# A three-layer macaron block on eight cores: bias through ScalarE, in-place staging, and three groups multiplied as x lands

### What does this kernel compute?

```python
x = x + 0.5 * ffn(layernorm(x), qweight, scales, scaled_zeros, bias)
x = x + attn(layernorm(x), mask, weight, bias)
x = x + 0.5 * ffn(layernorm(x), qweight, scales, scaled_zeros, bias)
# ffn:  w = qweight * scales + scaled_zeros (groups of 128 inputs), x @ w.T + bias
# attn: w = weight, each 32x32 block multiplied by (sum of its mask > 0), x @ w.T + bias
# x is 4 x 2048 x 4096 f32, w is 4096 x 4096; the tolerance allows bf16 products
```

### What does the change do?

The bias of slabs 1 to 7 is written into the PSUM bank by ScalarE before its first matmul, which then accumulates (`start` only in slab 0); GpSimd adds the bias to R only for slab 0. Normalized pieces are written in place in xnT, transposed from there, and copied back. GpSimd normalizes nearly all pieces of layer 0 and three of four in the other layers. A third ring area exists at the start, at G 31 and 63 and throughout layer 2; elsewhere its space is mask buffers (four, three before) or weight buffers. Weight tiles 0 to 15 and 240 to 255 have two buffers (three, and six, before). Scaled zeros are loaded straight to bf16 by GpSimd's DMA, masks by the queue of SyncE. VectorE interleaves the two passes of dequantization with other work.

```diff
 def w_slot(i):
-    return i % 3 if i < 16 else (i - 16) % 6
+    return (i - 16) % 6 if 16 <= i < 240 else i % 2

-def by_act(l, k):
-    return k < (2 if l else 1)
+def ring_slot(G):
+    if G < 3:
+        return G
+    if G < 63:
+        return 2 if G == 31 else (1 - G % 2 if G < 31 else G % 2)
+    return 2 if G == 63 else (1, 0, 2)[(G - 64) % 3]
+def by_act(l, t, k):
+    return k < 1 if l else t == 7 and k < 2
+def by_pool(l, t, k):
+    return not by_act(l, t, k)
+def masks_with(G):
+    at = [k for k in range(5, 28) if k % 4]
...
+    first = 4 * n if n < 10 else 40 + 3 * (n - 10)
+    return first, first + (4 if n < 10 else 3)
...
+        def load_mask(m):
+            if m >= 4:
+                sy.wait_ge(v_mr, m - 3)
+            else:
+                sy.wait_ge(p_free, 12)
+            sy.dma_start(out=mk[m % 4][:], in_=md[:, 512 * m:512 * (m + 1)]).then_inc(s_m[m % 4], 16)
...
+        def fill_bank(l, s, t):
+            sc.wait_ge(s_b, 16 * (8 * l + s + 1))
+            sc.wait_ge(v_ev, 8 * (8 * l + s - 1) + t + 1)
+            sc.activation(ps[t][:], bias_sb[:], AF.Identity).then_inc(a_pf, 1)
...
+            for s in range(1, NS):
+                for t in range(NB):
+                    fill_bank(l, s, t)
+                    if l == 2:
+                        store(s - 1, t)
...
+        def load_zeros(l, s):
+            if l or s:
+                g.wait_ge(v_w, 16 * slab_no(l, s))
+            if l == 2 and s == 0:
+                g.wait_ge(v_wm, WTILES)
+            g.dma_start(out=Z4[:], in_=bass.AP(zd, 512 * s, [[D, 32], [0, 4], [1, 512]])).then_inc(s_Z, 16)
...
+        def group_of_ffn(G, now):
+            stat = earlier_stats(now)
+            masks = list(range(*masks_with(G))) if G < 32 else []
+            for c in range(4):
+                times_scale(G, c)
+                if c < len(stat):
+                    slab_stats(*stat[c])
+                if c:
+                    plus_zero(G, c - 1)
+                if c >= 2 and masks:
+                    sum_mask(masks.pop(0))
+            plus_zero(G, 3)
+            for m in masks:
+                sum_mask(m)
...
+        for l, s, t in earlier_stats(62):
+            slab_stats(l, s, t)
+        dequantize(64)
+        boundary(1)
...
             if g == 0 and s:
+                te.wait_ge(a_pf, 56 * l + 8 * (s - 1) + t + 1)
...
         for t in range(NB):
             block(0, t)
-            if t < 7:
+            if t < 6:
                 for k in range(4):
                     transpose_piece(0, t + 1, k)
-            block(1, t)
+            block(1, t, (0, 7) if t == 6 else None)
+            if 4 <= t < 7:
+                block(2, t - 4)
+        for t in range(3, NB):
+            block(2, t)
```

More of the change, by code:

```diff
@@ L26, with ring_before, q_uses @@
 WTILES = 256
+def ring_slot(G):
[4 more added lines that the diff above has]
+    return 2 if G == 63 else (1, 0, 2)[(G - 64) % 3]
+def ring_before(G):
+    return max([k for k in range(G) if ring_slot(k) == ring_slot(G)], default=-1)
+DQ_ORDER = ([(G, c) for G in range(30) for c in range(4)] + [(31, 0), (31, 1)]
+            + [(30, c) for c in range(4)] + [(31, 2), (31, 3)]
+            + [(G, c) for G in range(64, NGRP) for c in range(4)])
+DQ_NO = {chunk: n + 1 for n, chunk in enumerate(DQ_ORDER)}
+def q_uses(G, c):
+    return len([1 for k, d in DQ_ORDER[:DQ_NO[G, c]] if d == c and ring_slot(k) == ring_slot(G)])
 def w_slot(i):
-    return i % 3 if i < 16 else (i - 16) % 6
+    return (i - 16) % 6 if 16 <= i < 240 else i % 2
 def w_uses(i):
@@ L79, in tr_last @@
     return last[-1] if last else None
+def masks_with(G):
+    at = [k for k in range(5, 28) if k % 4]
+    if G not in at:
+        return 0, 0
+    n = at.index(G)
+    first = 4 * n if n < 10 else 40 + 3 * (n - 10)
+    return first, first + (4 if n < 10 else 3)
 def build_nc():
@@ L115, in build_nc @@
     stU.close()
[L116 to L120, removed]
+    wst = [E(nc.sbuf_tensor(f"wst{i}", [128, 512], F32)) for i in range(2)]
+    stC = ExitStack()
+    ring.append(stC.enter_context(nc.sbuf_tensor("ring2", [128, 4096], BF16)))
+    stC.close()
     stM = ExitStack()
-    mk = [stM.enter_context(nc.sbuf_tensor(f"mk{i}", [128, 512], I32)) for i in range(3)]
+    mk = [stM.enter_context(nc.sbuf_tensor(f"mk{i}", [128, 512], I32)) for i in range(4)]
     stM.close()
-    wst += [E(nc.sbuf_tensor(f"wst{i}", [128, 512], F32)) for i in range(3, 6)]
+    wst += [E(nc.sbuf_tensor(f"wst{i}", [128, 512], F32)) for i in range(2, 6)]
     ps = [E(nc.psum_tensor(f"ps{t}", [128, 512], F32)) for t in range(NB)]
@@ L129, in sem @@
         return E(nc.semaphore(name))
+    s_id = sem("idn_in")
     s_x = [[sem(f"x_in{t}_{h}") for h in range(2)] for t in range(NB)]
-    s_q = [[sem(f"q_in{r}_{c}") for c in range(4)] for r in range(2)]
+    s_q = [[sem(f"q_in{r}_{c}") for c in range(4)] for r in range(3)]
     s_S = sem("S_in")
-    s_zf = sem("zf_in")
+    s_Z = sem("Z_in")
     s_b = sem("bias_in")
-    s_m = [sem(f"mask_in{i}") for i in range(3)]
+    s_m = [sem(f"mask_in{i}") for i in range(4)]
     s_wt = [sem(f"wt_in{i}") for i in range(6)]
-    s_id = sem("idn_in")
     s_y = sem("y_out")
@@ L162, in build_nc, with piece, slab_no @@
     a_te = sem("a_piece_copied")
-    a_z = sem("a_zeros")
+    a_pf = sem("a_bias_in_bank")
     g_xn = sem("g_piece")
     g_half = sem("g_bias_halved")
-    g_b = sem("g_bias")
+    g_b = sem("g_bias_added")
     def Rap(t, c, n):
         return R[:, t * D + c:t * D + c + n]
+    def piece(t, k):
+        return xnT[:, t * D + 1024 * k:t * D + 1024 * (k + 1)]
     def chunk(G, c):
[L173 to L180, removed]
+        return ring[ring_slot(G)][:, 1024 * c:1024 * (c + 1)]
+    def slab_no(l, s):
+        return s if l == 0 else 8 + s
     def block_done(eng, l, s, t):
@@ L193, in copied @@
         else:
-            eng.wait_ge(v_te, pieces(l, t, k, lambda *a: not copied_by_act(*a)))
+            eng.wait_ge(v_te, pieces(l, t, k, copied_by_dve))
     def normalized(eng, l, t, k):
-        if by_act(l, k):
-            eng.wait_ge(a_xn, pieces(l, t, k, lambda a, b, c: by_act(a, c)))
+        if by_act(l, t, k):
+            eng.wait_ge(a_xn, pieces(l, t, k, by_act))
         else:
-            eng.wait_ge(g_xn, pieces(l, t, k, lambda a, b, c: not by_act(a, c)))
+            eng.wait_ge(g_xn, pieces(l, t, k, by_pool))
     def sync_program(sy):
@@ L211, in load_scales, with load_q @@
             sy.dma_start(out=S4[:], in_=bass.AP(sd, 512 * s, [[D, 32], [0, 4], [1, 512]])).then_inc(s_S, 16)
[L213 to L223, removed]
-                sy.dma_start(out=chunk(G, c).bitcast(I16),
-                             in_=qd[4 * (G % 32) + c]).then_inc(s_q[G % 2][c], 16)
+        def load_q(G, c0, c1):
+            for c in range(c0, c1):
+                if ring_before(G) >= 0:
+                    sy.wait_ge(p_free, 4 * ring_before(G) + c + 1)
+                if G == 31:
+                    sy.wait_ge(v_mr, NMASK)
+                sy.dma_start(out=chunk(G, c).bitcast(I16),
+                             in_=qd[4 * (G % 32) + c]).then_inc(s_q[ring_slot(G)][c], 16)
+        def load_mask(m):
[4 more added lines that the diff above has]
+            sy.dma_start(out=mk[m % 4][:], in_=md[:, 512 * m:512 * (m + 1)]).then_inc(s_m[m % 4], 16)
         def load_wt(G):
             for i in range(8 * (G - 32), 8 * (G - 32) + 8):
-                if i < 3:
+                if w_before(i) >= 0:
+                    sy.wait_ge(v_wm, w_before(i) + 1)
+                elif w_slot(i) >= 2:
+                    sy.wait_ge(p_free, 4 * 32)
+                else:
                     sy.wait_ge(v_w, 4 * 32)
                     sy.wait_ge(v_bm, 1)
[L232 to L235, removed]
                 sy.dma_start(out=wst[w_slot(i)][:], in_=wd[i]).then_inc(s_wt[w_slot(i)], 16)
[L238 to L244, removed]
         def load_x(t):
@@ L249, in load_x @@
                              in_=x_in[128 * t:128 * (t + 1), 2048 * h:2048 * (h + 1)]).then_inc(s_x[t][h], 16)
+        load_q(0, 0, 1)
+        load_scales(0, 0)
+        load_q(0, 1, 4)
+        load_x(0)
         sy.dma_start(out=idn_sb[:], in_=idn).then_inc(s_id, 16)
[L252 to L256, removed]
+        load_q(1, 0, 4)
         for t in range(1, NB):
             load_x(t)
[L259 to L274, removed]
+            if t == 2:
+                load_q(2, 0, 4)
+        for G in range(3, 30):
+            if G % 4 == 0:
+                load_scales(0, G // 4)
+            load_q(G, 0, 4)
+            for m in range(*masks_with(G)):
+                load_mask(m)
+        load_q(31, 0, 2)
+        load_q(30, 0, 4)
+        load_q(31, 2, 4)
+        for G in range(32, 64):
+            load_wt(G)
+        for G in range(64, NGRP):
+            if G % 4 == 0:
+                load_scales(2, G // 4 % 8)
+            load_q(G, 0, 4)
     def scalar_program(sc):
@@ L287, in normalize @@
             sc.wait_ge(a_nmi, n)
```

(201 more changed lines are left out.)

145 lines of the change are left out of this document (48 added, 97 removed).

### What did one profiled run look like?

One profiled execution on the slowest core, in us unless ns is written; L12 is line 12 of the kernel. 1 busy time (PEld: TensorE's weight loads), 2 busy tenths in 40 slices (PEclk: granted clock), 3 DMA queues, 4 the chain that ended last, 5 costly groups with the idle time before them and its releaser, 6 DMA issues.

```text
span 1536.0 us, 20722 instructions; the slowest of 8 cores (1512.8 to 1536.0 us)
## 1 busy us (share of the span) xinstructions
PE 1402.1 (91%) x6775; PEld 651.2 (42%) x6912; DVE 988.7 (64%) x1349; ACT 125.5 (8%) x165; POOL 477.1 (31%) x476
## 2 busy tenths in 40 slices
PE   1769978989899886999999999996899999999999
PEld 1434433434334334444444444443544444444444
DVE  6957586777876876465465456447585775666664
ACT  1710000000000016100000000004500000000000
POOL 1562243223422314321121211212452422424332
PEclk9979989999999998999999999998999999999999
DMA  9724425234334232455455555451043343443342
GB/s 279 238 80 129 120 74 161 86 122 142 99 128 127 90 118 65 134 172 162 138 183 149 161 168 152 135 144 61 32 147 98 128 153 110 134 141 107 124 151 83
DMA packets 106233, 200.64 MB, mean 131 GB/s; under 512 B 11920, under 2 KB 18064, under 8 KB 104080
## 3 DMA queue, kind: packets, MB, share of 16 engines
q1 hardware_dynamic: 87696, 165.75, 35.2%
q10 hardware_dynamic: 18432, 33.56, 6.5%
HBM read 182.48 MB, written 16.78 MB: 130 GB/s over the span
## 4 chain that ended last, share of the span: by engine, by line
PE 71%; DVE 12%; DMA 7%; issue 6%; ACT 1%; POOL 1%; DVEq 1%; SPq 0%; ACTq 0%; POOLq 0%
PE ps L562 69%; DVE ring L395 6%; DMA mk<-md 4%; DMA ring<-qd 3%; PE ps L543 2%; DVE stats L439 2%; DVE R L429 1%; ACT xnT L306 1%; DVE ring L400 1%; DVE bmsum L455 1%; DMA bias_sb<-fb 1%; POOL xnp L364 0%; DMA wst<-wd 0%; ACT xnp L298 0%; DVE xnT L472 0%
## 5 line engine op out<-in xcount | busy, mean ns | idle before, releaser
L562 PE MATMUL ps<-ring,xnT 128*128 128x512 bf16 x6007 | 1353.8, 383 | 53.2 <-DVE ring L400 43.9
L562 PEld LDWEIGHTS ps<-ring,xnT 128*128 128x128 bf16 x6144 | 600.3, 99 | 774.6 <-issue 82.5
L377 POOL TENSOR_TENSOR R<-bias_sb,R 128x256 f32<-128x256 f32 x384 | 368.9, 995 | 314.8 <-DMA bias_sb<-ab 309.6
L395 DVE TENSOR_TENSOR ring<-ring,S 128x1024 bf16<-128x1024 int16 x256 | 324.8, 1269 | 125.8 <-DMA ring<-qd 125.7
L412 DVE TENSOR_TENSOR ring<-wst,bm 128x512 bf16<-128x512 f32 x256 | 167.3, 705 | 103.7 <-PE ps L562 89.7
L400 DVE TENSOR_TENSOR ring<-ring,Z 128x1024 bf16<-128x1024 bf16 x256 | 201.4, 787 | 46.4 <-DVE ring L395 46.4
L370 POOL TENSOR_SCALAR bias_sb<-bias_sb 128x256 f32<-128x256 f32 x32 | 34.7, 1083 | 551.0 <-DMA bias_sb<-fb 551.0
L543 PE MATMUL ps<-idn_sb,xnp 128*128 128x128 bf16 x768 | 64.6, 236 | 77.4 <-ACT xnp L298 34.7
L439 DVE BATCH_NORM_STATS2 stats<-R 128x6 f32<-128x512 f32 x192 | 126.6, 684 | 1.6
L364 POOL TENSOR_SCALAR xnp<-R,istd,nmi 128x1024 bf16<-128x1024 f32 x56 | 73.4, 1317 | 162.2 <-ACT nmi L285 92.6
L429 DVE SCALAR_TENSOR_TENSOR R<-ps,R 128x512 f32<-128x512 f32 x128 | 83.8, 680 | 56.0 <-PE ps L562 56.0
(11 more groups left out here) (8 smaller groups left out, 9.3 us busy)
## 6 DMA issues: line engine op xcount, KB each, us to landing
ring<-qd SPq DMA_DIRECT2D x256, 256.0 KB, 4.1
wst<-wd SPq DMA_DIRECT2D x256, 256.0 KB, 4.0
R<-x_in SPq DMA_DIRECT2D x16, 1024.0 KB, 27.2
mk<-md ACTq DMA_DIRECT2D x64, 256.0 KB, 5.6
y<-R ACTq DMA_DIRECT2D x64, 256.0 KB, 3.2
S<-sd SPq DMA_DIRECT2D x16, 256.0 KB, 4.7
zf<-zd SPq DMA_DIRECT2D x16, 256.0 KB, 6.0
bias_sb<-fb SPq DMA_DIRECT2D x32, 128.0 KB, 4.6
```

The lines of the kernel that those rows point to most:

```text
L377: g.tensor_tensor(r, bias_sb[:], r, ALU.add).then_inc(g_b, 1)
L395: v.tensor_tensor(w.rearrange("p (a b) -> p a b", a=2), w.bitcast(I16).rearrange("p (a b) -> p a b", a=2), bass.AP(S4, 0, [[512, 128], [0, ...
L562: ins = te.matmul(ps[t][:], xnT[:, t * D + 128 * k:t * D + 128 * (k + 1)], ring[G % 2][:, 512 * kk:512 * (kk + 1)], start=(k == 0), stop=( ...
```

### How fast was the old version?

| what | value |
|---|---|
| time, median of 3 | 1538.37 us (1531.5 to 1593.42) |
| profiled execution, time / span | 1537.55 us / 1536.0 us |
| PE busy | 1402.1 us (91%) |
| DVE busy | 988.7 us (64%) |
| ACT busy | 125.5 us (8%) |
| POOL busy | 477.1 us (31%) |
| matmuls, L562, idle before, and of that behind the dequantization L400 | 53.2 us, 43.9 us |
| mask sums, L455, x64: busy, idle before, waiting for the mask's DMA | 41.1 us, 70.2 us |
| bias additions, L377 on POOL, x384 | 368.9 us |
| dequantization L395, L400, mean of one | 1269 ns, 787 ns |

### What did the forecast say?

TensorE bounds layers 1 and 2; in layer 0 VectorE, waiting for masks, dequantizes late. Start 14, layer 0 33 and boundaries 8, less 11 for fewer weight buffers, give 44 us: 1537.55 to about 1493 us, range 1465 to 1522.

### Faster or slower?

The edit saved 4.5% of the run time.

The kernel went from 1538.37 to 1468.23 us (medians), a ratio of 0.9552 with a 95% interval of 0.9516 to 0.9589. Some executions fall in a slower state, in which one die is granted a lower clock, and all medians and ratios in this document are of the others. The profiled execution of after has a span of 1466.9 us on its slowest core, and a mean granted clock of 0.990 to 0.993 by core, against 0.972 to 0.978 before.

A forecast was written before the change was run, and what follows sets the result against it.

The forecast's parts named there:

- Layer 0, forecast 33 us: Slabs of layer 0: four mask buffers loaded ahead and no GpSimd bias additions beside VectorE save 33 of 45 us.
- No bias on GpSimd, counted in as a help: Layer 0: no bias additions on GpSimd beside VectorE, counted within the 33 us without a size of its own.
- The start, forecast 14 us: Start: with a third ring area, three of the third group's eight blocks run while x lands, saving about 14 us.
- First boundary, forecast a net gain of 2 us: Layers 0 to 1: normalizing on GpSimd without staging buffer gains perhaps 4 us; weight buffers cut to two cost 2.
- Second boundary, forecast a net loss of 5 us: Layers 1 to 2: normalizing on GpSimd gains perhaps 4 us; weight buffers cut from six to two cost 9.
- The charged wait: Second boundary: last sixteen tiles through two buffers, then scales, zeros and a dequantization, delay the accumulations; 9 us charged.
- The forecast's strongest way to a loss: Layer 0 gains nothing through two-buffer rounds and late zeros, boundaries lose 20 us each: 1565 us; chance of slower 0.08.

The follow-up runs named there:

- the three trials on before: The kernel before with masks spread evenly (1514.42 us), without the bias of slabs 1 to 7 (1531.09 us), and with masks spread and passes staggered (1498.91 us).

### Why was the prediction right, and its terms not?

The forecast was 1493 us in a range of 1465 to 1522; measured were 1468.23, 3 us from the range's lower end. The direction and the chief place were right, and the size was 44 us where 70.1 came; that this still fell inside the range owes much to the range's width, since every term of the sum was off. The main cause of the outcome is layer 0: 42.5 of the 69.1 us between the two profiled spans lie in its slabs, because VectorE, which had stood still in front of masks and between the two passes of a dequantization, now has the next weights ready when TensorE wants them.

- **Layer 0, forecast 33 us, came 42.5.** The forecast counted 45 us of pauses in all (from matmul records, of which some are missing; slab by slab, 61.1 us against 55.4 without a wait, it is 41) and took 33, because VectorE would stay near full; that reserve was not needed, since between 200 and 500 us of after VectorE is busy for 237.48 us and TensorE for 299.36 of 300. The forecast took the idle time at the mask sums (70.2 us) as the cause and was right on that: spreading the same masks evenly over three groups a slab, with the same three buffers, took the kernel before from 1532.4 to 1514.4 us. But the masks were only about half of it (20.0 of the 42.5 us). Staggering the two passes as well took it to 1498.9 us, and to this the forecast gave no price, though 46.4 us of pauses of 0.17 us stood in the profile of before. The slabs then took 413.9 us, and 400.5 in after; these last 13.4 us were not tested by themselves, and a fourth mask buffer, other queues and another order of VectorE's work came with them. The traces point to GpSimd's bias additions: the second pass takes 861 ns in the mean in the staggered kernel and 718 in after. Between median cores in place of the slowest ones the slabs gained 31.8 us, close to the 33 forecast, so the 42.5 are in part one slow core of before.
- **No bias on GpSimd, counted in as a help.** Taken away alone, with the masks in bursts, it changed nothing (ratio 0.999), although the second pass fell from 787 to 720 ns. That it pays once the waits for masks are gone is likely, but no run shows it alone. The Trainium skill, "SBUF — State Buffer", Who interferes with whom, has a VectorE instruction with two SBUF inputs contend with a GpSimd instruction that reads SBUF. The traces agree: this pass has both inputs in SBUF, and in the kernel before it took 0.95 us in the mean beside GpSimd's additions, 1.37 beside its normalizing, and never more than 0.69 where GpSimd was idle.
- **The start, forecast 14 us, came 6.9, and not for the reason given.** The forecast left the end of the first two groups at 94.7 us, put three of the third group's eight blocks into TensorE's gaps before it, and so ended the third group near 103. That step failed. The first two groups end near 105 us in after, and near 103 with all eight blocks put back behind them: a block of x comes every 8.6 us in place of 6.6, since VectorE now dequantizes the third group between the blocks' statistics and GpSimd normalizes four pieces a block in place of three; which of the two weighs more was not tested. Nor did the early blocks pay: with all eight put back the kernel took 1467.5 us, no more than after, because TensorE otherwise waits 2.0 us for the next slab's dequantization. The kernel before with masks spread and passes staggered reaches its first accumulation at 116.2 us too, with two ring areas (116.0 in after).
- **First boundary, forecast a net gain of 2 us, came 17.** Here the forecast failed most. It gave 4 us to normalizing on GpSimd without staging buffers, and took 2 us back for fewer weight buffers. Splitting the normalizing between ScalarE and GpSimd as before cost under 1 us in the time of the kernel (1468.9 us; 2.2 at the median core of the profiled execution). What it missed is that the third ring area lets VectorE mask the first weights of layer 1 ahead of the boundary. Masked inside it, as before, the kernel took 1477.0 us, 8.8 more; TensorE again waited 8.1 us for banks not yet accumulated, and the boundary itself, which then starts sooner, was 12.5 us longer. The other 4 to 5 us (staging buffers that no longer hold up the normalizing, transposes a block earlier, or another order of VectorE's small steps) were not told apart.
- **Second boundary, forecast a net loss of 5 us, came a gain of 2.6** (51.0 us to 48.5, allowing 1.7 for transposes that start one block earlier in the order). The charged wait is there, 9.96 us where 9 were charged, by the chain that was forecast: sixteen tiles in pairs through two buffers (3.5 us a pair where 4.5 were taken), scales and weights loaded behind them, then the dequantization, and only then the accumulations. What the forecast left out is that before had waits of its own there (5.0 us for a bank, 6.4 for a copy), with weights dequantized between the accumulations. In after that work stands ahead of them, and of these waits 3.5 us for a copy are left.
- **The forecast's strongest way to a loss** (1565 us, from zeros loaded late by GpSimd and stalls in each slab of layer 0) did not happen: the second pass waits 0.7 us in all.

Layer 1 takes about 3 us longer than before between the boundaries (618.0 to 1046.7, against 551.6 to 981.6 and a block of 1.7); about 2 of them are waits of 0.25 us at the start of each slab. Layer 2 behind the second boundary takes about 3 us less. The causes of both are open.

### What carries over to other kernels?

When an engine works in program order, a burst of small tasks larger than its buffers delays whatever stands behind it, so look at what the waiting engine would have done next, not at the size of its wait; spreading the burst can do what more buffers would. Price each relief against the wait that ends last: a faster pass was worth nothing while masks held the engine, and early matmuls were worth nothing, because TensorE then waited for the next dequantization; and what feeds early work can slow the chain that brings the data. At a boundary between stages, ask which engine's unrelated work sits between the steps that everyone waits for, and whether one more buffer lets it be done earlier.

### What did the runs show of the hardware?

Beside GpSimd's additions VectorE's 128x1024 bf16 addition took 0.95 us in the mean in the kernel before and 1.20 with the passes staggered; where GpSimd was idle it took 0.67 to 0.69 in before, in after and in the three trials on before. Two instructions of VectorE of which the second needs the first stand 0.17 us apart, 46.4 us over 256 pairs; with another instruction between them the idle time before the second fell to 0.7 us in all. In layer 0 (200 to 500 us) the mean granted clock rose from 0.96 to 1.00, the level of 2.4 GHz, when TensorE's short waits went. Behind its wait of 9.96 us at the second boundary of after TensorE had a granted clock of 0.50, the level of 1.2 GHz (991 to 997 us), and eight transposes took 1.01 us; at 1.00 (999 to 1003 us) they took 0.61.
